# A decoder prologue as one pipeline over rows, with cross-attention scores on two row halves

**Profile.** One profiled execution on the slowest core, in us unless ns is written; L12 is line 12 of the kernel. 1 busy time (PEld: TensorE's weight loads), 2 busy tenths in 40 slices (PEclk: granted clock), 3 DMA queues, 4 the chain that ended last, 5 costly groups with the idle time before them and its releaser, 6 DMA issues.

```text
span 2024.6 us, 80998 instructions
## 1 busy us (share of the span) xinstructions
PE 1831.5 (90%) x33507; PEld 1470.0 (73%) x33507; DVE 1591.9 (79%) x4082; ACT 1316.6 (65%) x2616; POOL 1353.8 (67%) x1002
## 2 busy tenths in 40 slices
PE   2667867999999999999999999999999999999984
PEld 1435435787888878877878788788778787888873
DVE  2586778998788888878887888888888878887851
ACT  2445545667776776677767777766776777777751
POOL 2173446676877777677767777776777677768752
PEclk9889989999999999999999999999999999999996
DMA  5234342111311111311213111113112131121101
GB/s 169 78 137 162 118 163 63 32 37 37 91 41 47 33 46 42 91 50 31 54 37 101 32 47 46 44 35 92 45 31 54 37 101 31 47 54 39 31 19 47
DMA packets 83099, 126.24 MB, mean 62 GB/s; under 512 B 41866, under 2 KB 55490, under 8 KB 82498
## 3 DMA queue, kind: packets, MB, share of 16 engines
q1 hardware_dynamic: 77352, 119.58, 19.8%
q10 hardware_dynamic: 5402, 1.71, 0.3%
HBM read 42.63 MB, written 25.16 MB: 33 GB/s over the span
## 4 chain that ended last, share of the span: by engine, by line
DVE 34%; PE 23%; issue 14%; ACT 11%; POOL 2%; DMA 0%; ACTq 0%; SPq 0%; POOLq 0%; DVEq 0%
DVE qk_s L1453 8%; DVE qk_c L1442 6%; DVE ssq L1465 6%; DVE bank L1409 4%; PE bank L929 3%; PE bank L1014 3%; PE bank L970 2%; DVE sdif L1419 2%; PE bank L1036 2%; PE bank L921 2%; PE bank L1053 2%; ACT prob L1166 2%; ACT qT L1149 2%; ACT sq L1177 2%; ACT f_h L1199 2%
## 5 line engine op out<-in xcount | busy, mean ns | idle before, releaser
L1274 POOL TENSOR_TENSOR qk_c<-qk_c,nrm 128x1024 f32<-128x1024 f32 x192 | 362.5, 1904 | 406.6 <-DVE nrm L131 406.6
L1322 POOL TENSOR_TENSOR qk_c<-qk_c,qk_s 128x1024 f32<-128x1024 f32 x192 | 451.7, 2373 | 8.4 <-DVE qk_s L1453 8.4
L1177 ACT ACTIVATE sq<-bank 128x512 f32<-128x512 f32 x384 | 232.8, 607 | 154.7 <-PE bank L1055 152.3
L1442 DVE TENSOR_TENSOR qk_c<-bank,rot 128x512 f32<-128x512 f32 x384 | 262.2, 683 | 66.2 <-ACT sq L1177 59.3
L1053 PE MATMUL bank<-w_hi,xT 128*128 128x512 f32 x576 | 280.4, 487 | 33.9 <-DVE qk_s L1453 26.1
L1453 DVE TENSOR_TENSOR qk_s<-bank,rot 128x512 f32<-128x512 f32 x384 | 261.0, 680 | 0.0
L1465 DVE TENSOR_REDUCE ssq<-sq 128x8 f32<-128x512 f32 x384 | 259.0, 675 | 0.0
L970 PEld LDWEIGHTS bank<-kT,qT 64*32 64x32 f32 x12288 | 181.0, 107 | 67.1 <-issue 67.0
L1055 PE MATMUL bank<-w_hi,xT 128*128 128x512 f32 x576 | 229.3, 398 | 0.0
L1054 PE MATMUL bank<-w_lo,xT 128*128 128x512 f32 x576 | 227.9, 396 | 0.0
L1014 PEld LDWEIGHTS bank<-v_back,pT 64*32 64x32 f32 x6144 | 187.6, 106 | 49.7 <-issue 49.4
(11 more groups left out here) (153 smaller groups left out, 3902.6 us busy)
## 6 DMA issues: line engine op xcount, KB each, us to landing
v_back<-v_own SPq DMA_DIRECT2D x96, 384.0 KB, 3.8
front_raw<-in_L_ffn_Wqkv_dram SPq DMA_DIRECT2D x18, 512.0 KB, 6.1
w_high<-front_high SPq DMA_DIRECT2D x18, 512.0 KB, 2.7
w_low<-front_low SPq DMA_DIRECT2D x18, 512.0 KB, 3.6
w_hi<-w_high SPq DMA_DIRECT2D x18, 512.0 KB, 3.8
w_lo<-w_low SPq DMA_DIRECT2D x18, 512.0 KB, 5.4
v_back<-v_own SPq DMA_DIRECT2D x72, 128.0 KB, 2.3
wo<-in_L_ffn_Wo_dram SPq DMA_DIRECT2D x6, 512.0 KB, 6.2
```

The source lines that it names most:

```text
L1177: act.activation(sq[:, n % 2, :], bank[n % 2][:, :], ACT.Square).then_inc(s["sqr"], 1)
L1274: pool.tensor_tensor(x, x, bcast(nrm[:, q.par(-1), HEADS * kind:HEADS * (kind + 1)], 2, DH), ALU.mult).then_inc(s["qkn"], 1)
L1322: pool.tensor_tensor(x, x, qk_s[:, kind, :], ALU.add).then_inc(s["rotd"], 1)
L1442: dve.tensor_tensor(qk_c[:, q.par(0), kind, 512 * half:512 * half + 512].rearrange("p (h d) -> p h d", d=DH), bank[n % 2][:, :].rearrange( ...
```

**Old kernel.**

| | before |
|---|---|
| time, median of three | 2029.3 us (2027.05 to 2031.14) |
| the profiled execution: its own time, its span | 2026.9 us, 2024.6 us |
| busy over the span: TensorE, VectorE, GpSimd, ScalarE | 90%, 79%, 67%, 65% |
| first and last matmul of the cross-attention's scores | 121.3 us, 271.5 us |
| first product of the stack | 298.7 us |
| granted TensorE clock, share of full speed, 50 to 100 us and from 400 us on | 0.83 and 1.00 |

**Reference program.**

```python
x = x + attn(layernorm(x), W_query, W_key, W_value)           # causal, one head of 128
x = x + xattn(ctx, ctx, layernorm(x), fm_w, fm_b, fc_w, fc_b)
x = x + ffn(layernorm(x), Wqkv, ..., b2)                      # six layers, window 32, 16 heads

def xattn(values, keys, query, fm_w, fm_b, fc_w, fc_b):       # 16 heads of 8
    # f(z) = [exp(z), exp(-z)], z = x @ fm_w.T + fm_b in each head: 16 features a head
    v, k, q = (feature_map(t, fm_w, fm_b) for t in (values, keys, query))
    scores = einsum('nqhd,nkhd->nhqk', q, k) / sqrt(128)      # 512 x 77 a head
    out = einsum('nhql,nlhd->nqhd', softmax(scores), v)
    return out.reshape(4, 512, 256) @ fc_w.T + fc_b
```

**Change tried.**

- The loops over the rows are unrolled. Tiles that a row fills (`xn`, `xnT`, `va`, `eq`, `xoT`) become double, or hold all four rows (`cxT`, `ek`, `vx`, `kx`). The next row's transposes and projections are issued inside the current row.
- Statistics are taken over parts of the tiles, as they come ready, with the temporary values of the reciprocal root in PSUM.
- Cross-attention goes in 32 steps of eight heads. Each step's scores are two matmuls, on rows 0 to 63 and 64 to 127, into two banks; VectorE, ScalarE and GpSimd work on 616 columns at once. Key features are made for four heads of each half, not for eight. No step is left empty between rows.
- The output bias becomes a row of the output weights, against a column of ones in the values.
- Weight parts are stored and loaded in turn, one column part at a time. The first layer is split last and stays in SBUF in `high` and `low`, which the stack reads; its store and its load are gone.
- The small inputs come in the order of their use, and the first attention waits only for its own.
- Each row of the result is copied to DRAM, and normalised, when it is ready.

```diff
-            bank=[ctx.enter_context(nc.psum_tensor(f"bank{i}", [P, 512], F32)) for i in range(8)],
+        banks = ctx.enter_context(nc.psum_tensor("banks", [P, 8 * 512], F32))
+            bank=[banks[:, 512 * i:512 * i + 512] for i in range(8)],
...
+    PAIRS_X = 2 * T
+    LAG = 3
+    XP = 4
+    LAYERS = [1, 2, 3, 4, 5, 0]
...
 sync:
+            for c in range(4):
+                load_raw(0, c)
+            for n in range(DEPTH - 1):
+                for c in range(4):
+                    store_part(n, c)
+                    load_raw(n + 1, c)
...
 gpsimd:
-            for layer in range(2):
-                for c in range(4):
-                    for half in range(2):
-                        low_weights(layer, c, half)
+            for layer in range(DEPTH):
+                scaled_tables(layer)
+            for n in range(2):
+                if n == 1:
+                    pool.wait_ge(s_xn, BATCH)
+                ...                                    # low_weights of all parts of n
+            for m in range(PAIRS_X):
+                pool.wait_ge(s_xi, m + 1)
+                x = xp[:, m % XP, :].rearrange("p (h s) -> p h s", s=CTX)
+                pool.tensor_tensor(x, x, bcast(xinv[:, m % XP, :], 2, CTX), ALU.mult).then_inc(s_xpn, 1)
+                if m % 2 == 1:
+                    low_weights(2 + m // 8, (m % 8) // 2, 0)
+                    low_weights(2 + m // 8, (m % 8) // 2, 1)
...
 tensor:
-                        pe.matmul(bank[3 + n % 2][:, 0:CW], eq[:, c // 2, P * g:P * g + P],
-                                  kx[:, c // 2, h0:h0 + 4, :].rearrange("p h s -> p (h s)"),
-                                  start=True, stop=True).then_inc(s_xs, 1)
+                for c in range(2):
+                    r = slice(64 * c, 64 * c + 64)
+                    last = pe.matmul(bank[pair_banks(m)[c]][:, 0:CW], eq[r, b % 2, e, P * g:P * g + P],
+                                     kx[r, e, b, :, :].rearrange("p h s -> p (h s)"), start=True, stop=True)
+                last.then_inc(s_xs, 1)
...
+            for m in range(PAIRS_X + LAG + 3):
+                if m < PAIRS_X:
+                    pair_score(m)
+                if 0 <= m - LAG < PAIRS_X:
+                    pair_T(m - LAG, 0)
+                if 0 <= m - LAG - 1 < PAIRS_X:
+                    pair_values(m - LAG - 1, 1)
+                if 0 <= m - LAG - 2 < PAIRS_X and (m - LAG - 2) % 2 == 1:
+                    combine((m - LAG - 2) // 2)
+                if 0 <= m - LAG < PAIRS_X:
+                    pair_T(m - LAG, 1)
+                    pair_values(m - LAG, 0)
+                if m % 8 == 4 and m // 8 + 1 < BATCH:
+                    transpose_query(m // 8 + 1)
+                if m % 8 == 6 and m // 8 + 1 < BATCH:
+                    query_features(m // 8 + 1)
...
 scalar, end of each row of the self-attention:
+                    if b == 0:
+                        prepare_features()
+                    else:
+                        for c in range(4):
+                            round_weights(b - 1, c)
 scalar, cross-attention, step m:
+                    pair_exp(m - 1)
+                    copy_pair(m - LAG, 0)
+                    copy_out((m - LAG - 1) // 2)            # where it is whole
+                    copy_pair(m - LAG, 1)
+                if m < PAIRS_X and m % 2 == 0:
+                    round_weights(2 + m // 8, (m % 8) // 2)
...
 vector:
-            dve.wait_ge(s_x, 16 * BATCH)
-            statistics()
-            dve.wait_ge(s_w, ALL_SMALL)
+            dve.wait_ge(s_x[0], 16)
+            statistics(stream, 0, GPB, bank[0])
+            normalise_row(0, 0)
+            for b in range(1, BATCH):
+                dve.wait_ge(s_x[b], 16)
+            statistics(stream, GPB, T, bank[0])
+            dve.wait_ge(s_wa, 16 * len(early))
...
+            def pair_max(m):
+                dve.wait_ge(s_xs, m + 1)
+                sc = pair_scores(m)
+                linked(link(dve.tensor_reduce(xmax[:, m % 2, :].rearrange("p (c h) -> p c h", c=2), sc, AX.X, ALU.max)))
+                need(dve, s_xp, m - 1)
+                dve.tensor_tensor(xd[:, m % 2, :].rearrange("p (c h s) -> p c h s", c=2, h=4), sc,
+                                  bcast(xmax[:, m % 2, :].rearrange("p (c h) -> p c h", c=2), 3, CTX),
+                                  ALU.subtract).then_inc(s_xd, 1)
...
-            dve.wait_ge(s_xadd, T)
-            statistics()
-            dve.wait_ge(s_skip, 16)
-            for j in range(T):
-                dve.tensor_scalar(stream[:, j, :], ...)
+                    if t % GPB < GPB - 1:
+                        add_out(t)
+                    else:
+                        finish_row(t // GPB)
...
 stack:
+    w_hi, w_lo = (k[n][:, 0:3 * INNER] for n in ("high", "low"))
+    w1_hi, w1_lo = (k[n][:, 3 * INNER:WCOLS] for n in ("high", "low"))
...
-                for n in range(3):
-                    load(0, n)
                 load_wo(0)
                 load_ffn(0)
```

More of the change, by code:

```diff
@@ L174, in front @@
 def front(nc, part, a, k):
[L178 removed]
+    banks, bank, stream, ident, mask, rot, high, low = (
+        k[n] for n in ("banks", "bank", "stream", "ident", "mask", "rot", "high", "low"))
     def sb(name, shape, dt=F32):
@@ new lines, in scores_row, with transpose_p @@
+                    pe.matmul(bank[3 + i][:, 0:P * (i + 1)], qp[:, P * i:P * i + P], xnT[:, b % 2, 0:P * (i + 1)],
+                              start=True, stop=True).then_inc(s_sc, 1)
+            def transpose_p(b, n):
+                pe.wait_ge(s_pa, GPB * b + n + 1)
+                need(pe, s_paT, GPB * b + n - 1)
+                tb = bank[7] if n % 2 == 0 else bank[1]
+                for c in range(n + 1):
+                    last = pe.transpose(tb[:, P * c:P * c + P], pa[:, n % 2, P * c:P * c + P], ident[:, :])
+                last.then_inc(s_paT_p, 1)
@@ new lines, in values_row, with context_T @@
+            def values_row(b, i):
+                pe.wait_ge(s_paT, GPB * b + i + 1)
+                need(pe, s_att, GPB * b + i - 1)
+                for c in range(i + 1):
+                    last = pe.matmul(bank[2 * (i % 2)][:, 0:P], paT[:, i % 2, P * c:P * c + P], va[:, b % 2, c, :],
+                                     start=(c == 0), stop=(c == i))
+                last.then_inc(s_pv, 1)
+            def context_T():
+                pe.wait_ge(s_w, 16 * len(small))
+                pe.wait_ge(s_pa, GPB * (BATCH - 1) + 1)
+                for b in range(BATCH):
+                    last = pe.transpose(bank[3][:, CTX * b:CTX * b + CTX], cx[:, b, :], ident[0:CTX, 0:CTX])
+                last.then_inc(s_cxT_p, 1)
@@ new lines, in context_features @@
+            def context_features():
+                pe.wait_ge(s_feat, 2)
+                pe.wait_ge(s_cxT, 1)
+                pe.wait_ge(s_pa, GPB * BATCH)
+                for e in range(2):
+                    pe.matmul(bank[4 + e][:, 0:BATCH * CTX], bdx[:, e, :], cxT[:, :, :].rearrange("p b s -> p (b s)"),
+                              start=True, stop=True).then_inc(s_zk, 1)
+                for b in range(BATCH):
+                    last = pe.matmul(bank[6][0:CTX, P * b:P * b + P], cxT[:, b, :], bd[:, :], start=True, stop=True)
+                last.then_inc(s_zv, 1)
@@ new lines, in pair_T @@
+            def pair_T(m, c):
+                if c == 0:
+                    pe.wait_ge(s_xpn, m + 1)
+                b = m // 8
+                if m == 0 and c == 0:
+                    pe.wait_ge(s_xnT, BATCH + 1)
+                elif m == 0:
+                    pe.wait_ge(s_paT, GPB * BATCH)
+                else:
+                    pe.wait_ge(s_xpT, 2 * m + c - 1)
+                    if m + LAG == 8 * b + 5 and c == 0:
+                        pe.wait_ge(s_xnT, min(2 * BATCH, BATCH + b + 2))
+                for h in range(4):
+                    o = CW * c + CTX * h
+                    last = pe.transpose(bank[(7, 1)[c]][0:CTX, P * h:P * h + P], xp[:, m % XP, o:o + CTX], ident[:, :])
+                last.then_inc(s_xpT_p, 1)
@@ new lines, in pair_values @@
+            def pair_values(m, c):
+                b, g, e = m // 8, (m % 8) // 2, m % 2
+                pe.wait_ge(s_xpT, 2 * m + c + 1)
+                if m == 0 and c == 0:
+                    pe.wait_ge(s_vx, 1)
+                    pe.wait_ge(s_att, T)
+                if e == 0 and c == 0:
+                    need(pe, s_xadd, GPB * b + g - 1)
+                    if m == 2:
+                        pe.wait_ge(s_xn, BATCH + 2)
+                n = 2 * e + c
+                for h in range(4):
+                    last = pe.matmul(bank[2 * (g % 2)][VW * h:VW * h + VW, P * n:P * n + P], vx[:, b, 4 * n + h, :],
+                                     xpT[:, c, P * h:P * h + P], start=True, stop=True)
+                last.then_inc(s_xav, 1)
@@ new lines, in combine @@
+            def combine(t):
+                pe.wait_ge(s_xoT, t + 1)
+                if t == 0:
```

(164 more changed lines are left out.)

524 lines of the change are left out of this document (214 added, 310 removed).

**Estimate beforehand.** The change was taken to act only on the prologue, with TensorE the limit in its cross-attention. Savings of 13 + 17 + 2 + 27 + 10 = 69 us gave 2029 - 69 = 1960 us, between 1942 and 1985.

**Effect.** The edit saved 3.2% of the run time.

The kernel after takes 1964.7 us (median of four, 1963.1 to 1971.4), where the one before took 2029.1 us in the same session: a ratio of 0.9683, with a 95% interval of 0.9666 to 0.9700, or 64.4 us less. The profiled execution took 1971.4 us, with a span of 1969.6 us. One execution of one later experiment, the one that starts the first row late, took 7936.5 us; nothing on record explains it, and it is left out of every number.

A forecast was written before the change was run, and what follows sets the result against it.

The forecast's parts named there:

- The start: Prologue up to the first attention: dropping the first normalisation's 16.7 us wait for output weights, against twelve tiles' statistics, saves 13 us.
- The self-attention: Self-attention in the prologue: rows overlap by little more than two projections but take in eight weight roundings; 2 us saved.
- The gap between the attentions: Between the attentions: sixteen tiles' statistics and the second layer's rounding move beside the last attention rows; 17 us saved.
- The cross-attention: Cross-attention in the prologue: row halves and one pipeline without drains, less wider VectorE work; 27 us saved.
- The row halves: Cross-attention scores, 47.9 us busy: two 64-row halves should run side by side, 24 us of TensorE less.
- TensorE is the limit: Cross-attention, 220 to 240 us: TensorE busy 17.9 us of 20, VectorE 13.9, so TensorE was taken as the limit.
- The missing drains: Cross-attention: one pipeline without drains between rows gives some 8 us more.
- The 5 us set against the gain: Cross-attention: each step waits on twice as wide VectorE work, put at 5 us lost.
- The end: Prologue's end, 280 to 294 us: statistics of four tiles and no load of the first layer's parts; 10 us saved.

**Why the prediction was right, and where its terms were not.**

**The main cause.** The prologue ended 63.2 us sooner, 235.5 us against 298.7, and the time fell by 64.4 us, near the 69 us forecast. Two things carry most of it. The first row no longer waits for the cross-attention's output weights: with that wait put back the stack began 22.1 us later, and the kernel took 27 us more. And the cross-attention runs over all rows as one pipeline: with its pipeline run empty between the rows the stack began 28.2 us later, and the kernel took 34 us more. The two row halves of the scores are worth 5.2 us of the prologue (11 us of time), and the statistics' place outside the gap between the attentions 6.3 us (7 of time). In the prologue the four come to 61.8 us. These were each taken out alone; that they add up was not tried, and the other parts of the change (the bias as a row of the weights, the first layer kept in SBUF, the temporary values in PSUM) were not taken out at all. The time moved by more than the prologue in three of the four runs, as the unchanged end of the program, which takes between 93.8 and 102.2 us from trace to trace, was long in them (98.4 to 102.0 us).

**The sum is nearer than its terms.** The forecast counted five stretches of the prologue. Two came out 20.8 us better than forecast, the start and the gap, and three 26.6 us worse. That these nearly cancel is luck; the prediction gives no reason for it.

**The start: forecast 13 us, measured 26.1.** The mechanism, a dropped wait for a load, was right. The term was mis-sized because it set the statistics of the other twelve tiles against the gain, and nothing for the first row's own statistics coming sooner. The twelve ran while TensorE and ScalarE prepared the first row. The first normalisation began at 8.0 us instead of 31.9, which is 7.2 us more than the wait of 16.7, and the way from there to the first exponential became shorter, 8.3 us instead of 10.5.

**The self-attention: forecast 2 us less, measured 15.6 us more.** This step failed. It counted an overlap of rows and took the work moved into them as nearly free. Four rows stood 14.6 to 15.1 us apart before. After, row 1 begins 16.9 us after row 0, row 2 12.9 us later, and row 3 19.2 us later: the statistics of eight tiles stand on VectorE ahead of row 3's normalisation, and ScalarE idles 7.0 us for what hangs on it. The last row takes 17.3 us instead of 6.4. The context's features and the first query row are made in it: on VectorE 4.3 us of normalisations and 3.2 us of key features stand ahead of the row's additions, and TensorE idles 3.4 us for these. With all of the statistics and the first query row moved behind the self-attention it ended 3.8 us sooner. The 7.3 us that ScalarE waits in row 1 for the feature weights look like the culprit and are not: with that wait taken away the stack began 1.6 us sooner, and the time did not fall.

**The gap between the attentions: forecast 17 us, measured 24.7.** The moved block was right in kind, and is worth less than the term: with the statistics of all tiles put back as one block the gap came to 14.8 us, 11.3 more. What the term did not have is that VectorE, which it read as busy with statistics, was held up by GpSimd. Before the change the eleven steps of the reciprocal root took 12.6 us beside GpSimd's work and the four normalisations 4.35 us; in the block put back, with GpSimd idle, they took 2.3 and 1.12 us. That makes 13.5 us, and the rest of the shrinking is 13.4. The root's temporary values lie in PSUM now, and its steps take 0.16 to 0.17 us beside GpSimd too, but GpSimd's work has also moved, and the two were not tried apart. This term and the one before are one account: start of the self-attention to start of the cross-attention fell from 78.9 to 69.8 us, 9.1 us where 19 were forecast.

**The cross-attention: forecast 27 us, measured 22.4.** The total is close because sizes were off against each other. The row halves were put at 24 us, half of the scores' busy time. The halves do run side by side (26.9 us busy, against 45.0 with all 128 rows in otherwise the same kernel), which is 18.1 us, and the stage shortened by 6.7 us only. The forecast took the halving from the stack's matmuls on tiles of 64 rows by 32 columns, 12288 of 218 ns in 212.5 us: that is 12.6 at a time, and so more than two row halves, and no measure of them. The step that failed is "TensorE is the limit": that held before, when TensorE was busy 17.9 us of 20 and VectorE 13.9. After, VectorE is busy 19.1 us of 20 in the part of each row where it takes statistics and normalises, and there a faster matmul brings little: with all 128 rows VectorE was busy 19.1 us there too. The Trainium skill, TensorEngine Tiling (Array Packing), section PSUM Bottleneck, warns that tiling speeds up TensorE but not the emptying of PSUM. By that rule VectorE, which reads the scores out of PSUM for the maxima and the differences, is next; the trace agrees, with 50.7 us of its 109.4 in these two. The missing drains were put at 8 us, and putting them into the new kernel cost 28.2 us of the prologue. There each drain holds the row's own statistics as well, and it lowers the granted clock, from 0.93 to 0.78 over the stage. The 5 us set against the gain for twice as wide VectorE steps have no run of their own; VectorE was busy 116.0 us in the stage before and 109.4 after.

**The end: forecast 10 us, measured 5.6.** The term took the whole load of the first layer's parts. The load's last part took 4.4 us, but ScalarE's and GpSimd's first steps of the stack ran meanwhile, and they take nearly as long: from the stack's first instruction to its first product it was 4.8 us before and is 4.5 without the load. The other 5.3 us are the shorter way to there from the last output product, 7.0 us instead of 12.3, with statistics and normalisations of four tiles instead of sixteen.

**What the terms left out.** VectorE's normalisations became longer, 827 ns in the mean instead of 446, because more of them run beside GpSimd. With GpSimd's subtractions cut to 8 columns the kernel was 9 us faster, nearly all of it in the cross-attention. The Trainium skill, SBUF — State Buffer, section Who interferes with whom, has it that VectorE and GpSimd share one pair of ports as an exclusive lock, which operations such as `tensor_scalar` can need; the traces agree, with four of them in 1.2 us where GpSimd is idle and 4.0 us where it works.

**What to carry to other kernels.**

When work is moved beside other work, look for the engine it lands on and the order in which that engine takes it: a block that was a gap of its own comes back as a wait, if it stands ahead of an operation that the next row needs. A busy share of 90% tells what a faster engine brings only as long as the next one is far behind; here VectorE was at 70% in the same stretch and took over as soon as TensorE was relieved and VectorE got the statistics too. A long wait on an engine of the chain is worth nothing when a second chain of the same length runs under it, so take it away in a run before counting it. A busy share can hide a wait as well: a step of the root counted as 1.18 us of busy VectorE beside GpSimd and as 0.17 us where GpSimd was idle, so the price of a block is better read where its neighbours are quiet. And a pipeline's drain costs its idle time and the clock that falls in it.

**What the runs showed of the hardware that was not expected.**

- Four normalisations of 128x128 fp32 on VectorE took 1.19 us with GpSimd idle and 4.03 us beside its elementwise work; single ones ranged from 298 to 1318 ns.
- Small VectorE steps on 128x16 fp32 with all operands in SBUF took 0.17 to 0.18 us with GpSimd idle and up to 1.19 us beside it. With one input and the temporary values in PSUM, on 128x4, they took 0.16 to 0.17 us beside GpSimd's subtraction as well.
- The 64 fp32 score products of 64x128 by 308 columns (128 matmuls in the trace), in pairs on the two row halves, were busy 26.9 us in all; on all 128 rows, 45.0 us.
- The same 1048 matmuls of the cross-attention were busy 114.7 us at a mean clock of 0.93, and 134.2 us at 0.78, where three gaps of 5.5 us had come between them.
- The program's end, unchanged by any edit, took 93.8 us in one trace and up to 102.2 us in the seven others, at a mean clock of 0.82 and down to 0.74.
